# Writing out the image loop of a MetaFormer block's attention stage on all five engines

## The edit

The `Fori` loop over passes 3 to 14 goes, on all five engines; a Python loop writes all passes out with a constant image number. The work of a pass stays the same, and the semaphore targets become constants. Where the looped form always loaded the input of image `(img + 2) % 16`, the written-out pass 14 loads nothing, so there is one load of 768 KB less, and the wait in pass 15 counts 16 loads instead of 17.

```diff
@@ sp_image, pass B - 1
-            sp.wait_ge(s_x, 16 * (B + 1))
+            sp.wait_ge(s_x, 16 * B)
@@ the block of the attention stage
         def _(pe):
             pe_image(pe, -1, 1, attend=False)
             pe_image(pe, 0, 0)
-            pe_image(pe, 1, 1)
-            pe_image(pe, 2, 0)
-            with pe.Fori(0, B // 2 - 2) as i:
-                for k in range(2):
-                    pe_image(pe, i * 2 + 3 + k, 1 - k)
-            pe_image(pe, B - 1, 1)
+            for img in range(1, B):
+                pe_image(pe, img, img % 2)
             pe_image(pe, B, 0, attend=False)
...
```

More of the change, by code:

```diff
@@ L1156, in _ @@
             sp_image(sp, 0, 0)
-            sp_image(sp, 1, 1)
-            sp_image(sp, 2, 0)
-            with sp.Fori(0, B // 2 - 2) as i:
-                for k in range(2):
-                    sp_image(sp, i * 2 + 3 + k, 1 - k)
-            sp_image(sp, B - 1, 1)
+            for img in range(1, B):
+                sp_image(sp, img, img % 2)
             sp_image(sp, B, 0)
@@ L1181, in _ @@
             act_image(act, 0, 0)
[L1182 to L1187, removed]
+            for img in range(1, B):
+                act_image(act, img, img % 2)
             act_image(act, B, 0, attend=False)
@@ L1193, in _ @@
             pool_image(pool, 0, 0)
[L1194 to L1199, removed]
+            for img in range(1, B):
+                pool_image(pool, img, img % 2)
             pool_image(pool, B, 0)
@@ L1207, in _ @@
             dve_image(dve, 0, 0)
[L1208 to L1213, removed]
+            for img in range(1, B):
+                dve_image(dve, img, img % 2)
             dve_image(dve, B, 0, attend=False)
```

## What the kernel has to compute

```python
x = x + conv_ref(ln_c(x), temperature, qkv_w, qkv_b, proj_w, proj_b)
t = to_tokens(x)
t = t + ffn_ref(ln_t(t), gate_w, gate_b, w1, b1, w2, b2)
return from_tokens(t, x)

# conv_ref: 8 heads of 24
qkv = x_flat @ qkv_w.T + qkv_b
q, k = l2norm(q), l2norm(k)
attn = softmax(einsum('bhnd,bhmd->bhnm', q, k) * temperature)
out = einsum('bhnm,bhmd->bhnd', attn, v) ... @ proj_w.T + proj_b

# ffn_ref: 4 experts, the best 2 of each token
probs = softmax(x @ gate_w + gate_b)
masked = probs on the top 2, divided by their sum
h = gelu(x @ w1[e] + b1[e]);  y = h @ w2[e] + b2[e]
out = sum over e of masked[e] * y[e]
```

## Baseline

| | |
|---|---|
| time, median of 3 runs | 2689.95 us (2688.51 to 2692.71) |
| the profiled execution: own time, span | 2691.2 us, 2689.5 us |
| busy share of the span: PE, PEld, DVE, ACT, POOL | 91%, 49%, 62%, 66%, 53% |
| instructions traced | 58849 |
| L818 exponentials on ACT | 1024, mean 1024 ns, 1007.9 us |
| L717 score matmuls on PE | 2048, means 386 and 384 ns, 602.4 us |
| instruction queues (q8, q14) | 226 packets, 2.74 MB, 0.4% of the DMA engines |

### Profiler output for the unedited kernel

One profiled execution on the slowest core, in us unless ns is written; L12 is line 12 of the kernel. 1 busy time (PEld: TensorE's weight loads), 2 busy tenths in 40 slices (PEclk: granted clock), 3 DMA queues, 4 the chain that ended last, 5 costly groups with the idle time before them and its releaser, 6 DMA issues. The chain is left out here.

```text
span 2689.5 us, 58849 instructions
## 1 busy us (share of the span) xinstructions
PE 2451.9 (91%) x18693; PEld 1304.9 (49%) x18693; DVE 1673.7 (62%) x4869; ACT 1768.1 (66%) x2228; POOL 1419.0 (53%) x1137
## 2 busy tenths in 40 slices
PE   4799999999999999999999974999999999999975
PEld 2334334333433333343343222777777777777754
DVE  5657767766776686687678555555555555555522
ACT  2587777778777777777777752555555555555542
POOL 2434534533543554454355323777777777777750
PEclk9799999999999999999999997999999999999988
DMA  4221112212211211221121344444444444444429
GB/s 98 56 60 38 53 44 59 55 45 58 54 45 50 60 49 43 57 56 52 49 57 51 112 139 157 158 153 174 166 154 162 168 165 157 158 178 157 153 84 334
DMA packets 160582, 276.56 MB, mean 103 GB/s; under 512 B 21828, under 2 KB 129844, under 8 KB 150884
## 3 DMA queue, kind: packets, MB, share of 16 engines
q1 hardware_dynamic: 141908, 245.43, 28.4%
q0 software_dynamic: 13392, 27.97, 2.8%
q10 hardware_dynamic: 5056, 0.42, 0.2%
HBM read 174.07 MB, written 49.69 MB: 83 GB/s over the span
## 5 line engine op out<-in xcount | busy, mean ns | idle before, releaser
L818 ACT ACTIVATE probs<-ps_s 128x1024 f32<-128x1024 f32 x1024 | 1007.9, 1024 | 251.9 <-PE ps_s L717 246.0
L1391 POOL TENSOR_TENSOR h_split<-h_f,h_split 128x512 f16<-128x512 f32 x444 | 551.8, 1243 | 237.7 <-ACT h_f L1368 230.4
L730 PE MATMUL ps_o<-probs,v_aug 128*32 128x512 f32 x4096 | 551.2, 611 | 22.8 <-DVE o_sb L844 21.9
L1364 ACT ACTIVATE h_split<-ps_h,packs 128x512 f16<-128x512 f32 x444 | 305.1, 687 | 391.8 <-PE ps_h L1318 386.0
L1318 PE MATMUL ps_h<-m_xn_t,packs 128*128 128x512 f16 x2220 | 553.7, 380 | 0.5 <-DVE m_xn_t L1453 0.5
L1084 POOL TENSOR_TENSOR inv_norm<-sumsq,minus_half 128x16 f32<-128x16 f32 x128 | 376.2, 2939 | 281.6 <-DVE sumsq L1027 281.1
L1332 PE MATMUL ps_y<-packs,h_split 128*128 128x192 f16 x5328 | 511.9, 245 | 0.6 <-POOL h_split L1391 0.6
L1332 PEld LDWEIGHTS ps_y<-packs,h_split 128*128 128x128 f16 x5328 | 453.1, 97 | 105.1 <-POOL h_split L1391 1.0
L717 PE MATMUL ps_s<-stacks_odd 98*128 98x512 f16 x1024 | 301.5, 386 | 26.8 <-ACT probs L818 13.4
L717 PE MATMUL ps_s<-even 98*128 98x512 f16 x1024 | 300.9, 384 | 13.1 <-ACT probs L818 11.2
L1368 ACT ACTIVATE h_f<-ps_h,packs 128x512 f32<-128x512 f32 x444 | 301.7, 679 | 0.0
(11 more groups left out here) (213 smaller groups left out, 2807.4 us busy)
## 6 DMA issues: line engine op xcount, KB each, us to landing
packs<-expert_pack SPq DMA_DIRECT2D x74, 1635.0 KB, 6.7
even<-heads SPq DMA_DIRECT2D x192, 96.0 KB, 2.3
stacks_odd<-heads SPq DMA_DIRECT2D x192, 96.0 KB, 2.3
tile_rows<-sorted_rows SPq DMA_DIRECT2D x37, 400.0 KB
tokens<-in_x_dram SPq DMA_DIRECT2D x17, 768.0 KB, 5.5
y_in<-y_tokens SPq DMA_DIRECT2D x16, 768.0 KB, 8.6
out_dram<-y_out SPq DMA_DIRECT2D x16, 768.0 KB, 6.7
even<-heads SPq DMA_DIRECT2D x128, 48.0 KB
```

Source lines behind the costliest of these rows:

```text
L730: mm = pe.matmul(ps_o[32 * j:32 * j + 32, :], v_aug[:, par, m, g * GH + j, :], probs[:, (GH * p + j) % PRING, i * HALF:(i + 1) * HALF], st ...
L818: act.activation(probs[:, u % PRING, :], ps_s[:, u % 2, :, :].rearrange("p f n -> p (f n)"), ACT.Exp).then_inc(s_probs, 1)
L1364: act.activation(h_split[:, n % HSPLIT, 0, :], ps_h[:, n % HBUF, :], ACT.Gelu, bias=bias1(par, slot, k), scale=1.0 / WSCALE)
L1391: pool.tensor_tensor(h_split[:, n % HSPLIT, 1, :], h_f32[:, n % HBUF, :], h_split[:, n % HSPLIT, 0, :], ALU.subtract).then_inc(s_h, 1)
```

## On the chip

The edit saved 1.2% of the run time.

The written-out kernel takes 2656.84 us (2656.51 to 2658.93, 4 runs), the kernel before 2691.07 us beside it (4 runs): a ratio of 0.9878, 95% interval 0.9864 to 0.9892, or 34.2 us less. The profiled execution took 2656.79 us, its span is 2655.1 us.

A forecast was written before the change was run, and what follows sets the result against it. TensorE's waits per pass or turn were taken to bound the attention stage. Edges of 26 us and register arithmetic of 14 made 40 us; some 37 us less was expected, giving 2653 us, range 2645 to 2667.

The forecast's parts named there:

- A pass costs 92.0 us once written out: Attention stage: image 2, already written out, takes 90.3 us plus a gap of 1.8; two such passes take 184.2 us.
- An edge costs 4.3 us, six turns make 26 us: Image loop's back edge: 2.8 us of gap and 1.5 us of slow start a turn, called the safe part.
- The prediction's rows: Image loop: a turn takes 190.9 us against 184.2 for two passes like image 2; 6.7 us a turn, 40 over six.
- Register arithmetic, 14 us: Looped attention passes: the other 14 us, 1.2 an image, put down to register arithmetic ahead of the waits.
- TensorE hardly rests, so whatever makes it wait sets the end: Attention stage: whatever makes TensorE wait per pass or turn sets the end; the stages behind are not touched.
- The load left out is off the path: Input loads of the image loop: the one load left out is off the path; no size given.
- Straight code might be fetched too slowly: Written-out passes: one engine's fetch falls behind 3.8 us a pass, twelve lose 46 us, 2699 us; chance of slower 0.03.
- the clock falls with it, as the prediction read: Behind the back edge: eight value matmuls take 1.94 us instead of 1.06, so the pause also costs clock.

## Looking back

### Why the prediction was right in its sum, and which engines it left out

The main cause of the 34.2 us: the loop cost time in two ways, and writing the passes out removes both. At each of its five back edges the sequencer of TensorE (which takes up its instructions) stood still for 3.5 to 4.1 us, those of ScalarE and VectorE for 2.7 to 3.1 us, while the code of the next turn was brought in; their pauses hide one another, and the chain lost some 4 us an edge, 20.8 us in all. And in every looped pass VectorE's register instructions, which compute the targets of its waits, held up the chain by about a microsecond, 16.0 us in all, of which a run with these instructions and no back edge shows 10.3. With VectorE alone kept in the loop and the four other engines written out the kernel took 2691.4 us, as much as with all five loops (2687.9 beside it); with all written out it is 2656.8.

**"A pass costs 92.0 us once written out" (from the one full pass that already was): right.** It is what the forecast rests on, and all twelve passes came to 92.0 us. A pass that stands in the same trace in both forms is a good ruler; no model was needed.

**"An edge costs 4.3 us, six turns make 26 us": right by the edge, wrong by the count.** Six turns have five back edges. The sixth branch leaves the loop: it took 0.08 us, and the gap behind it is 1.8 us like any other. Measured over the five edges: gaps of 4.1, 4.6, 4.1, 4.1 and 4.1 us, 12.5 us more than five of 1.7; and first passes of 93.0, 93.0, 95.1, 92.2 and 93.0 us, 8.3 us more than five of the 91.6 us that the first turn's first pass takes. Together 20.8 us. This is the mis-sized term, 5 us too large. The prediction's rows gave 40 us for six turns, and the forecast took 37 without a reason for the difference; with five edges its own terms give 35.5 (5 x 4.3 + 14). That the forecast came within 4 us of the measured time is in part luck.

**"Register arithmetic, 14 us": near in size, without an engine named.** Between the starts of images 3 and 15 the change saved 36.8 us; less 20.8 leaves 16.0 us, 1.3 a pass. With VectorE alone in the loop the passes without an edge took 91.4 us instead of 90.2, so VectorE's loop makes nearly all of it. A kernel without any back edge, in which VectorE alone computes its wait targets from a register, took 10.3 us more than the written-out one from the first to the last exponential of the attention stage. In it, as with four or six passes to a turn, the first two passes lose about a microsecond and most later ones 0.5 us; why the first two lose more stays open, and with it the rest of the 16.0 us.

**"TensorE hardly rests, so whatever makes it wait sets the end", read on TensorE's rows alone: the weak step.** TensorE's idle time at the edge had no named releaser, and that is its own branch:

```profile
L1172 PEldq COMPARE_BRANCH  x6: 83/3480/4027, 551.6 to 1505.3; - x6
L1210 DVEq COMPARE_BRANCH  x6: 55/63/69, 555.6 to 1509.4; - x6
```

But that it pauses for itself does not say that it would go on if it didn't. The second row, VectorE's branches in the kernel before, shows why: VectorE comes to its first branch at 555.6 us, when TensorE goes on, and rests until 558.6, before TensorE needs it. With TensorE alone written out the kernel took 2694.9 us against 2689.2 before: no gain, since TensorE then ran ahead into the same pause of VectorE and waited for it in the pass that follows. With TensorE alone in the loop it took 2675.3 us, and its 155 register instructions a pass, of 33 ns on average, cost nothing, for its passes without an edge took 90.1 us, as written out. VectorE has 229 of them in a pass, of 40 ns; that they cost time because they stand between instructions on which TensorE waits is a reading, and the waits were not taken apart. Losses at one edge hide one another: TensorE's loop alone cost 18 us, VectorE's alone 35, ScalarE's 5, and all together 34. The forecast held because the change takes all of them away at once; read on TensorE's rows, it would have missed for any one engine's loop.

**"The load left out is off the path": right.** With GpSimd and the sync engine alone in the loop, and the load back, the kernel took 2654.5 us.

**"Straight code might be fetched too slowly" (the way to the other side): did not happen.** The instruction queues moved 0.37 MB in 280 us where the loop moved 0.52 (the prediction expected about the same), and no pass had a gap.

What makes an edge long is the length of the turn's code. Every engine's instruction records, counted from branch to branch, beside the time from a taken branch to the next record of the engine's sequencer:

```
engine, loop                                    records a turn   us
SyncE, images (before)                                      98   0.3
GpSimd, images (before)                                    110   0.3
ScalarE, expert tiles (before)                             102   0.24
ScalarE, images (before)                                   465   2.7 to 3.1
VectorE, expert tiles (before)                              94   0.28
VectorE, images (before)                                   973   2.8 to 3.0
TensorE, expert tiles by 2 (before)                        914   0.3
TensorE, expert tiles by 4 (an experiment)                1826   4.3 to 5.2
TensorE, images (before)                                  2954   3.5 to 4.1
TensorE, expert tiles by 8 (an experiment)                3650   3.5 to 3.9
```

The rows of the expert tiles show it: with TensorE's turns of four tiles instead of two, and two tiles ahead of the loop written out, the written-out kernel went from 2656.8 to 2682.0 us, with seven long branches. In the 4.8 us around the edge at 551 us the instruction queues of the kernel before carried four packets:

```profile
q8 instruction: 2, 0.03, 2.7%
q14 instruction: 2, 0.02, 1.0%
```

The first one begins 1.06 us after TensorE's branch; in the kernel after none begins between 549 and 555 us. Where one engine alone is in the loop, the packets can be told apart. Between TensorE's first branch and its next instruction (547.98 to 551.52 us), with TensorE alone in the loop:

```profile
q8 instruction: 1, 0.02, 1.9%
```

and between VectorE's (552.02 to 554.89 us), with VectorE alone in the loop:

```profile
q14 instruction: 1, 0.01, 1.0%
```

So it is in all five pauses of each: a packet of 16 KB begins 0.9 to 1.2 us after TensorE's branch and one of 8 KB 1.0 to 1.3 us after VectorE's, and at the sixth branch, which leaves the loop, none does. With ScalarE alone in the loop an 8 KB packet begins 0.9 to 1.0 us after each of the five. In the tile loop of the kernel before, with its short turns, no packet lies between any branch and the next instruction on any of the four engines. So the long pause goes with code that has to be brought back; what fills the 1.4 to 1.6 us from the end of TensorE's packet to its next instruction is not shown.

The Trainium skill has a rule for this: by "Runtime: NRT & Kernel Launch", section "Instruction fetch mechanics", code is streamed forward through a small buffer, and a "taken branch whose target isn't in the current 2-page window forces a DMA fetch of the target page before execution can continue". The packets agree with the rule. By that page's figures, 512 instructions for most engines and 2048 for TensorE, ScalarE's turn of 465 records and TensorE's of 1826 would still fit. Here both were long: the longest short turn had 914 records on TensorE and 110 on the other engines, and no run has a length between these and the long ones.

The pause is dearer than its length, because the clock falls with it, as the prediction read. At the edge at 742 us TensorE had been idle for 2.7 us, and the windows behind it are (the stretch, its length, the busy time of PE, PEld, DVE, ACT and POOL; last three columns: granted clock, DMA share, GB/s):

```profile
745.00:747.00 2.00, 0.49 (x3) 0.26 (x4) 0.79 (x3) 0.00 (x0) 0.39 (x1) 0.98 0.07 18
747.00:749.00 2.00, 2.00 (x11) 0.30 (x9) 0.00 (x0) 1.72 (x2) 0.00 (x0) 0.50 0.00 0
749.00:751.00 2.00, 2.00 (x14) 0.93 (x8) 0.36 (x2) 0.32 (x2) 0.00 (x0) 0.66 0.02 4
```

0.50 is the lower of the two levels, 1.2 GHz, and TensorE works at it right when it has something to catch up. This also sorts the five first passes of a turn: the one of 92.2 us has no fall of the clock behind its edge (granted clock 1.00 from 1126 to 1134 us), the three of 93.0 us have one each, and the one of 95.1 us has two (0.57 from 938 to 942 us and 0.73 from 966 to 972).

### What to carry to other kernels

Before a loop is written out, look at its branch in the sequencer's rows: a turn of some hundred instructions (under a thousand on TensorE) went round in 0.3 us and gained nothing by being written out, a longer one (465 records or more, 1826 on TensorE) made its engine pause for 2.4 to 5.2 us a turn. Count back edges, not turns, and ask of each engine by itself whether its pause or its register work is on the path: a pause at the same edge as one of the busiest engine hides behind it, and shows only when the other is gone. Making a cheap loop's turns longer, to have fewer of them, can make it dear: four tiles a turn instead of two cost 25 us.

### What the runs showed of the hardware beyond expectation

A turn of twice the length made TensorE's branch twenty times as long: 0.21 us at 914 records a turn, 4.2 to 5.2 us at 1826, and no more than that at 3650 (3.4 to 3.9 us). TensorE's record of a taken branch contains the pause, while on VectorE and ScalarE the branch itself is 0.04 to 0.07 us and the pause stands behind it; who looks only at branch durations sees just one of the three. And register instructions took 5.1 us of sequencer time a pass on TensorE without any effect, and 9.3 us on VectorE with 0.5 to 1.3 us of effect: what a pass lost was far less than they took.
